# A state-space scan kernel: the skip product D*x moved from TensorE to ScalarE, the norm's root kept in PSUM, and new slots

### Which function is being tuned?

```python
B_, S_, P_, D_ = (2, 128, 64, 256); L_ = 4; DI_ = 2 * D_; DS_ = 16; DC_ = 4; DR_ = D_ // 16

def rmsnorm(x, w, eps=1e-05):
    return x * jax.lax.rsqrt(jnp.mean(x * x, axis=-1, keepdims=True) + eps) * w

def mamba_block(x, ip_w, cw, cb, xp_w, dtp_w, dtp_b, A_log, Dp, op_w):
    xz = jnp.einsum('bsd,ed->bse', x, ip_w)
    xi, z = jnp.split(xz, 2, axis=-1)
    conv = jax.lax.conv_general_dilated(xi.transpose(0, 2, 1), cw[:, None, :], (1,), [(DC_ - 1, 0)],
                                        feature_group_count=DI_) + cb[:, None]
    xi = jax.nn.silu(conv.transpose(0, 2, 1))
    dt, Bm, Cm = jnp.split(jnp.einsum('bse,fe->bsf', xi, xp_w), [DR_, DR_ + DS_], axis=-1)
    dt = jax.nn.softplus(jnp.einsum('bsr,er->bse', dt, dtp_w) + dtp_b)
    dA = jnp.exp(dt[..., None] * -jnp.exp(A_log))
    dBu = dt[..., None] * Bm[:, :, None, :] * xi[..., None]
    # scan over the tokens t: h = dA_t * h + dBu_t;  ys_t = sum over the 16 states of h * C_t
    y = ys.transpose(1, 0, 2) + xi * Dp
    y = y * jax.nn.silu(z)
    return jnp.einsum('bse,de->bsd', y, op_w)
...
for l in range(L_):
    h = h + mamba_block(rmsnorm(h, norm_w[l]), ...)
h = rmsnorm(h, final_norm_w)
# then three transformer layers (self attention, cross attention, feed forward), which the change doesn't touch
```

### What was edited?

- ScalarE starts the sums: once the gate of window n-1 has read Y, it writes D*x of window n into Y by four activations of 192 columns with a scale for each partition (SEED_SLOT = 3), and TensorE adds the 16 states' products onto that. Window 0 still multiplies by the diagonal matrices. The diagonal matrices of D are no longer spread and loaded for layers 1 to 3.
- TensorE adds nothing of window n before its slot 4 (ADDS_FROM) and then up to two states in a slot until it has caught up; the products have 8 buffers where they had 6.
- The norm's reciprocal root: ScalarE writes log and root into the PSUM bank of the mean square, and VectorE reads the root there, where both were in SBUF before.
- The slots of nearly all projections and reads move; GpSimd makes its drives 3 states ahead where it was 6, and steps*x in slot 8 where it was 10. With DIRECT_STATES empty, the new `direct` holds for the first two states of the launch alone, and the split of the drives between VectorE and GpSimd stays.

```diff
...
@@ -137,20 +137,25 @@
 LAG = 2
+ADDS_FROM = 4
+SEED_SLOT = 3
 KEEP = 4
 DRIVE_LEAD = 2
-POOL_LEAD = 6
+POOL_LEAD = 3
+DIRECT_LEAD = 6
+DIRECT_STATES = ()
+Z_FIRST = False
 POOL_STATES = (2, 4, 5, 8, 13, 14)
 KI2 = KI // 2
-ITEMS_AT = {0: [('cv', 1, 1), ('cv', 1, 0)], 2: [('xp', 1, 0), ('dt', 1, 0), ('dt', 1, 1)], 5: [('out', -1, 0)], 7: [('ms', 2, 0)], 8: [('z', 1, 0)], 9: [('z', 1, 1)], 10: [('xi', 2, 1)], 11: [('xi', 2, 0)]}
-READS_AT = {3: [('cv', 1, 0), ('cv', 1, 1)], 4: [('xp', 1, 0)], 6: [('dt', 1, 0), ('dt', 1, 1)], 8: [('out', -1, 0)], 9: [('ms', 2, 0)], 11: [('z', 1, 0), ('z', 1, 1)], 12: [('xi', 2, 1)], 15: [('xi', 2, 0)]}
+ITEMS_AT = {1: [('cv', 1, 0), ('cv', 1, 1), ('xp', 1, 0)], 2: [('dt', 1, 1)], 3: [('dt', 1, 0)], 5: [('out', -1, 0)], 6: [('ms', 2, 0)], 7: [('z', 1, 0)], 8: [('z', 1, 1)], 9: [('xi', 2, 0), ('xi', 2, 1)]}
+READS_AT = {4: [('cv', 1, 0), ('cv', 1, 1), ('xp', 1, 0)], 6: [('dt', 1, 0), ('dt', 1, 1)], 8: [('out', -1, 0)], 9: [('ms', 2, 0)], 10: [('z', 1, 0)], 12: [('z', 1, 1)], 13: [('xi', 2, 1)], 15: [('xi', 2, 0)]}
 FINAL_AT = 11
 GATE_SLOT = 4
-POOL_DTX_SLOT = 10
+POOL_DTX_SLOT = 8
 NORM_SLOT = 11
 AHEAD = 2
 SQUARE_SLOT = 9
-RATES_SLOT = 15
+RATES_SLOT = 10
 FIRST_WINDOW = -2
@@ -185,19 +190,46 @@
     return g >= POOL_LEAD and g % DS in POOL_STATES
+def direct(g):
+
+    return g < DRIVE_LEAD or DIRECT_LEAD <= g < NU * DS and g % DS in DIRECT_STATES and not by_pool(g)
+
+
+def b_in_psum(g):
+
+    return DRIVE_LEAD <= g < NU * DS and not by_pool(g) and not direct(g)
+
+
+def before_scan(g):
+
+    early = [g + DIRECT_LEAD] if g + DIRECT_LEAD >= DRIVE_LEAD and direct(g + DIRECT_LEAD) else []
+    return early + ([g + DRIVE_LEAD] if b_in_psum(g + DRIVE_LEAD) else [])
+
+
+VECTOR_ORDER = list(range(DRIVE_LEAD)) + [d for g in range(NU * DS) for d in before_scan(g)]
+VECTOR_TURN = {d: i + 1 for i, d in enumerate(VECTOR_ORDER)}
+
+
+def vector_drives(g):
+
+    return max([VECTOR_TURN[d] for d in range(g) if d in VECTOR_TURN][-DS:], default=0)
+
+
 def pool_drives(g):
     return sum(by_pool(i) for i in range(g))
-def vector_drives(g):
-
-    return g - pool_drives(g)
-
-
-def b_in_psum(g):
-
-    return DRIVE_LEAD <= g < NU * DS and not by_pool(g)
+def adds_in_slot(n, j):
+
+    if n < 0:
+        return []
+    if n == 0:
+        return [j - LAG] if j >= LAG else []
+    if j < LAG:
+        return [n * DS + j - LAG]
+    done = lambda i: n * DS + min(i + 1 - LAG, 2 * (i + 1 - ADDS_FROM)) if i >= ADDS_FROM else n * DS
+    return list(range(done(j - 1), done(j)))
 def cut(cols, step=BANK):
@@ -220,11 +252,11 @@
-        NBB, NDA, NG, NZ, NW = 10, 2, 6, 3, 2
+        NBB, NDA, NG, NZ, NW = 10, 2, 8, 3, 2
-        DD = sb("skip_diagonals", [P, 2, KI, P])
+        DD = sb("skip_diagonals", [P, KI, P])
@@ -356,21 +389,15 @@
-                    wait(sp, s_skip, 16 * (l - 1))
-                    sp.wait_ge(s_spread, 32 * l - 16)
+                    sp.wait_ge(s_spread, 16 * l)
-                    sp.dma_start(diag_slots[:, NTAP:NDIAG], a["mamba_a"][l, :, A_D:A_D + KI],
-                                 allow_slow_non_contiguous=True).then_inc(s_spread, 16)
-                    sp.wait_ge(s_spread, 32 * l + 16)
+                    sp.wait_ge(s_spread, 16 * l + 16)
-                    wait(sp, s_y, NCH * (l - 1) * DS)
-                    sp.dma_start(DD[:, l % 2, :, :].rearrange("p c m -> p (c m)"),
-                                 diag_rows[:, NTAP * P:NDIAG * P]).then_inc(s_skip, 16)
@@ -481,7 +508,7 @@
-                        pe.wait_ge(s_hn, n + 1)
+                        work.when_taken(pe, ("ms", n, 0))
@@ -526,30 +553,26 @@
                 def add_up(n, s):
                     g, length = n * DS + s, TM
-                    if s == 0:
-                        wait(pe, s_gate, n)
-                        if n // NCH:
-                            pe.wait_ge(s_skip, 16 * (n // NCH))
-                        else:
-                            pe.wait_ge(s_first, KI)
-                        if n == 0:
-                            pe.wait_ge(s_pact, 2 * KD)
+                    if s == 0 and n == 0:
+                        pe.wait_ge(s_first, KI)
+                        pe.wait_ge(s_pact, 2 * KD)
+                    if s == 0 and n:
+                        pe.wait_ge(s_seed, n)
                     pe.wait_ge(s_hc, g + 1)
                     for x, y in cut(KI * length):
-                        mm = pe.matmul(Y[:, x:y], IDENT[:, :], G[:, g % NG, x:y], start=(s == 0), stop=(s == DS - 1),
+                        mm = pe.matmul(Y[:, x:y], IDENT[:, :], G[:, g % NG, x:y], start=(g == 0), stop=(s == DS - 1),
                                        skip_group_check=True)
                     mm.then_inc(s_y, 1)
-                    if s == 0:
+                    if g == 0:
                         for c, x, y in block_cuts(length):
-                            pe.matmul(Y[:, x:y], DD[:, n // NCH % 2, c, :], XS[:, n % 2, x:y], start=False, stop=False,
+                            pe.matmul(Y[:, x:y], DD[:, c, :], XS[:, n % 2, x:y], start=False, stop=False,
                                       skip_group_check=True)
                 keep_busy(10)
                 pre_projection()
                 for n in range(FIRST_WINDOW, NU):
                     for j, items in enumerate(window_items(n, ITEMS_AT)):
-                        g = n * DS + j - LAG
-                        if g >= 0:
+                        for g in adds_in_slot(n, j):
                             add_up(g // DS, g % DS)
                         for it in items:
                             item(*it)
@@ -600,15 +623,20 @@
                         act.preload_act_table_set("silu_and_others")
                     src = work.when_full(act, (kind, n, i))
                     done = work.done((kind, n, i))
-                    if kind in ("ms", "final"):
-
-                        length = QB if kind == "final" else TM
-                        wait(act, s_fin if n == NU else s_hn, i if n == NU else n)
-                        if (n, i) == (NU, 1):
+                    if kind == "ms":
+
+                        act.activation(src[:, TM:2 * TM], src[:, 0:TM], ACT.Ln, bias=EPSC[:, 0:1]).then_inc(s_ln, 1)
+                        act.wait_ge(s_ln, n + 1)
+                        act.activation(src[:, 0:TM], src[:, TM:2 * TM], ACT.Exp, scale=-0.5).then_inc(s_rstd, 1)
+                        return
+                    if kind == "final":
+
+                        wait(act, s_fin, i)
+                        if i:
                             act.wait_ge(s_lnorm, 1)
-                        act.activation(RSTD[:, 0:length], src[:, 0:length], ACT.Ln, bias=EPSC[:, 0:1]).then_inc(done, 1)
+                        act.activation(RSTD[:, 0:QB], src[:, 0:QB], ACT.Ln, bias=EPSC[:, 0:1]).then_inc(done, 1)
                         work.when_taken(act, (kind, n, i))
-                        act.activation(RSTD[:, 0:length], RSTD[:, 0:length], ACT.Exp, scale=-0.5).then_inc(s_rstd, 1)
+                        act.activation(RSTD[:, 0:QB], RSTD[:, 0:QB], ACT.Exp, scale=-0.5).then_inc(s_rstd, 1)
                         return
                     start, length = tokens(n)
                     pair = src[:, 0:2 * length].rearrange("p (j t) -> p j t", j=2)
@@ -674,6 +704,14 @@
                         ins = act.activation(b_copy(g), BC[:, ahead % NBB, 0, 0:length], ACT.Copy)
                     ins.then_inc(s_da, 1)
+                def seed(n):
+
+                    act.wait_ge(s_gate, n)
+                    for c in range(KI):
+                        ins = act.activation(Y[:, c * TM:(c + 1) * TM], XS[:, n % 2, c * TM:(c + 1) * TM], ACT.Copy,
+                                             scale=WA[:, n // NCH % 2, A_D + c:A_D + c + 1])
+                    ins.then_inc(s_seed, 1)
+
                 act.wait_ge(s_zero, 4)
                 pre_projection()
                 for n in range(FIRST_WINDOW, NU):
@@ -683,6 +721,8 @@
                     for j, items in enumerate(window_items(n, READS_AT)):
                         if n >= 0 and j + AHEAD < DS:
                             decays(n, j + AHEAD)
+                        if j == SEED_SLOT and n >= 1:
+                            seed(n)
                         if j == SQUARE_SLOT and n == -2:
                             squares(0)
                         for it in items:
@@ -779,11 +819,12 @@
                     dve.wait_ge(s_rstd, n + 1)
                     if l:
                         dve.wait_ge(s_wa[l % 2], 16 * (l // 2 + 1))
+                    rstd = work.bank(("ms", n, 0))[:, 0:length]
                     for k in range(KD):
                         ins = dve.scalar_tensor_tensor(out=HNB[:, n % 2, k, 0:length], in0=hT[:, k, start:start + length],
-                                                       scalar=WA[:, l % 2, A_NORM + k:A_NORM + k + 1], in1=RSTD[:, 0:length],
```

(21 more changed lines are left out.)

### What does the profiler show before the change?

The page is one execution under the profiler, slowest core; times in us unless marked ns, Lnnn a source line. Parts: engine busy times, 40 slices in busy tenths (PEclk is TensorE's granted clock), DMA queues, the critical chain, the costliest instruction groups (busy, mean ns, idle before and its releaser), DMA issues.

```text
span 1212.7 us, 16858 instructions; the slowest of 8 cores (1197.0 to 1212.7 us)
## 1 busy us (share of the span) xinstructions
PE 1104.0 (91%) x5592; PEld 795.5 (66%) x5592; DVE 778.7 (64%) x992; ACT 740.2 (61%) x1797; POOL 662.8 (55%) x518
## 2 busy tenths in 40 slices
PE   8688899899899899879788889999999999999988
PEld 7566677676676676646456578555666878555676
DVE  1858998988988898888367772155563632265142
ACT  4778889879879879875366634455452233455121
POOL 0567988988898898897267621055451110055010
PEclk9888999999999899889899999999998999999898
DMA  5723422433335222220600031200011130200000
GB/s 173 145 70 103 123 71 75 99 108 118 106 59 139 78 67 74 73 72 20 223 2 1 2 139 36 104 1 1 1 40 65 48 126 1 104 1 1 0 1 9
DMA packets 45796, 81.30 MB, mean 67 GB/s; under 512 B 12560, under 2 KB 41232, under 8 KB 43536
## 3 DMA queue, kind: packets, MB, share of 16 engines
q1 hardware_dynamic: 45712, 80.24, 22.1%
HBM read 78.35 MB, written 1.90 MB: 66 GB/s over the span
## 4 chain that ended last, share of the span: by engine, by line
PE 40%; DVE 4%; ACT 3%; issue 3%; POOL 1%; DMA 0%; SPq 0%; DVEq 0%; ACTq 0%
PE PS L1364 5%; PE PS L1451 5%; PE PS L1373 5%; PE PS L1319 4%; PE PS L1390 4%; PE PS L1300 3%; PE PS L1459 3%; PE PS L1294 3%; PE PS L1308 2%; PE PS L1340 2%; ACT probs L1565 1%; PE PS L1327 1%; PE PS L1331 1%; PE PS L1284 1%; PE PS L1437 1%
## 5 line engine op out<-in xcount | busy, mean ns | idle before, releaser
L750 POOL TENSOR_TENSOR states_times_c<-drives_and_states,b_c 128x768 f32<-128x768 f32 x192 | 322.2, 1688 | 99.0 <-DVE drives_and_states L827 88.2
L827 DVE TENSOR_TENSOR_SCAN drives_and_states<-decays,drives_and_states 128x772 f32<-128x772 f32 x192 | 333.6, 1755 | 26.4 <-ACT decays L669 23.4
L539 PE MATMUL Y<-states_times_c,identity 128*128 128x512 f32 (+1 forms) x768 | 284.1, 514 | 33.0 <-DVE mamba_gates L835 21.8
L669 ACT ACTIVATE decays<-steps,minus_a 128x192 f32<-128x192 f32 x768 | 280.1, 411 | 54.6 <-DVE drives_and_states L827 53.7
L1239 POOL TENSOR_TENSOR probs<-probs,inverse_sums 128x512 f32<-128x512 f32 x160 | 162.5, 1045 | 196.7 <-DVE inverse_sums L1750 196.7
L539 PEld LDWEIGHTS Y<-states_times_c,identity 128*128 128x128 f32 x768 | 149.4, 200 | 147.2 <-issue 110.9
L1565 ACT ACTIVATE probs<-PS,minus_max 128x512 f32<-128x512 f32 x160 | 109.0, 692 | 66.4 <-DVE minus_max L1744 66.4
L814 DVE TENSOR_TENSOR drives_and_states<-steps_times_x,decays 128x768 f32<-128x768 f32 x121 | 113.6, 938 | 34.4 <-ACT decays L674 33.1
L1744 DVE TENSOR_REDUCE minus_max<-PS 128x1 f32<-128x512 f32 x160 | 99.4, 683 | 45.0 <-PE PS L1364 45.0
L742 POOL TENSOR_TENSOR drives_and_states<-steps_times_x,b_c 128x768 f32<-128x768 f32 x69 | 125.3, 1815 | 1.9 <-DVE steps_times_x L802 1.9
L1373 PEld LDWEIGHTS PS<-identity,probs 128*128 128x128 f32 x640 | 71.1, 143 | 50.7 <-issue 32.6
(11 more groups left out here) (173 smaller groups left out, 1540.9 us busy)
## 6 DMA issues: line engine op xcount, KB each, us to landing
b_c<-bc_rows SPq DMA_DIRECT2D x192, 192.0 KB, 3.1
self_weights<-self_w SPq DMA_DIRECT2D x2, 3072.0 KB, 14.7
cross_weights<-cross_w SPq DMA_DIRECT2D x2, 3072.0 KB, 10.5
ff_weights<-ff_w SPq DMA_DIRECT2D x2, 3072.0 KB, 10.0
mamba_weights<-mamba_a SPq DMA_DIRECT2D x3, 1423.0 KB, 8.2
out_weights<-out_w SPq DMA_DIRECT2D x4, 1024.0 KB, 5.1
conv_diagonals<-diagonals SPq DMA_DIRECT2D x3, 1024.0 KB, 7.5
mamba_out_weights<-mamba_b SPq DMA_DIRECT2D x4, 512.0 KB, 9.1
```

What stands on the lines that cost most here:

```text
L539: mm = pe.matmul(Y[:, x:y], IDENT[:, :], G[:, g % NG, x:y], start=(s == 0), stop=(s == DS - 1), skip_group_check=True)
L669: ins = act.activation(scanned(DAR[:, g % NDA, :], n)[:, k, 1:1 + length], DT[:, n % 2, k * length:(k + 1) * length], ACT.Exp, scale=NEGA[ ...
L750: pool.tensor_tensor(blocks(G[:, g % NG, :], n), scanned(H[:, g % DS, :], n)[:, :, 1:1 + length], BC[:, g % NBB, 1, 0:length].unsqueeze(1) ...
L827: dve.tensor_tensor_scan(H[:, s, 0:w], DAR[:, g % NDA, 0:w], H[:, s, 0:w], 0.0, ALU.mult, ALU.add).then_inc(s_scan, 1)
```

### How long did it take before?

| | |
|---|---|
| median of 3 runs | 1214.11 us (1208.75 to 1216.24) |
| the profiled execution, its own time | 1214.47 us |
| its span on the slowest core | 1212.7 us (cores 1197.0 to 1212.7) |
| first and last gate of the state-space windows | 99.3 us and 574.2 us |
| busy share of the whole span | PE 91%, PEld 66%, DVE 64%, ACT 61%, POOL 55% |

### Faster or slower?

Run time went up by 1.6%.

The changed kernel takes 1233.45 us (median of 4 runs, 1232.34 to 1233.62) beside 1213.25 us for the kernel before: the ratio is 1.0158, 95% interval 1.0125 to 1.019. It is slower by about 20 us, where 1200 us was forecast with a range of 1186 to 1215.

What follows compares the result with a forecast made beforehand. No single engine was taken to bound the kernel; VectorE and ScalarE pace each other. Terms -1.9 - 0.3 + 0.9 = -1.3 us a window, over 11 windows -14 us, so 1214 - 14 = 1200 us, range 1186 to 1215.

Steps and rivals of the forecast that it cites:

- The norm with its root in PSUM: In VectorE's stream, the norm's two operations fall to 0.45 us each, 1.9 us a window less, on the path.
- The write of D*x on ScalarE: Four activations just ahead of the silu burst, 1.5 us a window, of which 0.9 us count on the path.
- TensorE's relief: TensorE loses skip products, 1.4 us a window, and its gate wait, 1.2 us; worth about 0.3 us a window.
- GpSimd's shorter lead: In the state-space windows, GpSimd makes its drives fewer states ahead; said to cost little, with no size given.
- the sentence on the other side: Seed (D*x write) and convolution reads form one ScalarE burst, TensorE's late sums delay projections: window grows 1 us, 1225 us.
- the bursts: ScalarE falls behind at silu, softplus and table loads, so VectorE waits 4.8 us a window for decays.

### Why was the prediction wrong: the norm's gain came, and the new slots took back more?

**The norm with its root in PSUM: the size right, the way only in part.** The prediction took 1.9 us a window out of VectorE's stream for it, 21 us in all. The two operations fell from 2.8 to 0.7 us a window, and with this part of the change alone the kernel took 1199.3 us, a ratio of 0.982 (0.975 to 0.990). What made the old norm slow is seen in the timeline of the kernel before: its two operations of 192 columns, with both tensors in SBUF, took 3.29 us together and ended 0.2 us behind a GpSimd instruction that ran beside them; with the root in PSUM the pair takes 0.71 us beside such an instruction. The Trainium skill, GPSIMD Engine Reference, section 1 Specifications, says that GpSimd's SBUF interfaces are shared with VectorE, with contention for VectorE instructions that have two SBUF inputs. The traces agree: 1434 ns on average with two, 399 ns with one.

That the whole 2.1 us seemed to reach the end was partly luck. Windows of the kernel before in which TensorE's granted clock stayed at 1.00 took 42.63 us; with the root in PSUM they take 42.06, only 0.6 us less, and VectorE waits 1.7 us at the gate for TensorE where it waited 0.2. The rest came from the other windows, those of up to 46.04 us with a stretch at half clock: on the slowest core none of the nine compared is left. The prediction had no term for the clock. Why the clock stays up with the shorter norm is not shown by any run.

**The write of D*x on ScalarE: its size was right, its place on the path wrong.** Four activations cost 1.46 us a window, and 1.5 was said; the prediction put 0.9 us of them on the path. With D*x left out of all windows but the first the kernel took 1232.8 us beside 1233.5, and its gates came at the same times within 0.1 us. The write runs while VectorE scans behind the gate, and the decays that follow it can't begin until that scan has ended: the changed kernel waits 24.0 us there in a stretch of 306 us (seven windows), and 36.2 without the write.

**TensorE's relief: no gain that shows.** The skip products and the wait for the gate did go, 8.6 us of the latter in the same stretch. TensorE then waited more elsewhere: 22.8 us for the silu at x_proj's product, the one that gives B, C and the input of the steps.

**The slots: the step that failed.** The sum had no term for the moved reads and products; GpSimd's shorter lead was said to cost little, and the rest was left to the sentence on the other side. That sentence did name a burst of ScalarE with the decays' buffers empty and TensorE's late start, but at 1 us a window and 1225 us, and slower by over 1% had a chance of only 0.09. Between the kernel with the root in PSUM alone (0.982) and the changed one (1.016) lie 3.4%, 42.0 and 45.9 us a window, and the runs put them down to two moves, each of which is enough by itself to lose the norm's gain:

- ScalarE's burst one slot later. Reading the convolution's products means a table load, silu, silu of the gates and a table load; with x_proj's read behind them ScalarE makes no decays for 4.9 us, and only two states' decays are made ahead. Read in slot 3, the burst begins while VectorE still has the gate, two scans and a drive to do. In slot 4 ScalarE must first wait for the scan behind the gate to make one more state's decays, and then less than two scans are left to cover the burst: VectorE stood 4.08 us in a window of the changed kernel. Moved by one slot with nothing else changed, the reads took the kernel with the root in PSUM alone from a ratio of 0.982 to 1.021, and VectorE's gaps in slots 6 and 7 from 0.6 to 4.4 us a window.
- TensorE's sums begun late. With no sums before slot 4, TensorE has nothing to do while it waits for the silu, and then adds four states before it comes to the out product. ScalarE, strict in its order, waits for that product (17.1 us in the stretch where it was 6.6 before the change), and VectorE for the decays behind it. Begun late with nothing else changed, the sums took the kernel with the root in PSUM alone from 0.982 to 1.015, and VectorE's gaps in slots 11 to 14 from none to 3.7 us a window. Put back in time in the changed kernel, with x_proj's product behind the first two sums, they took it from a ratio of 1.0158 to 1.0015, and those gaps from 1.7 to 0.2. It is then still 2.0% above the kernel with the root in PSUM alone, with 3.8 us a window of gaps in slots 6 and 7.

So the main cause of the measured outcome is the new order, not the new work: the root in PSUM gained about 1.8%, and the new order cost about 3.4%. In the changed kernel's VectorE the late burst shows as 3.5 us of new gaps a window in slots 6 and 7 and the late sums as 1.7 in slots 11 to 14, against the kernel with the root in PSUM alone. One move of the new tables gained: VectorE's wait for TensorE's last sums at the gate, 1.6 us a window with the root in PSUM alone, is 0.2 in the changed kernel. It is as long, 1.6 us, with D*x on ScalarE and the slots of before, and gone where TensorE makes the convolution's products behind the window's last sum instead of ahead of it. This is one reason why the two costs, 3.9% and 3.3% each alone, come to 3.4% together; what else is in it was not shown. The burst's place was moved back in the changed kernel only once, with TensorE's products left too late for it, and that run (ratio 1.035) doesn't tell. D*x on ScalarE in the slots of before with the sums in time was not run, and the other slots that moved (the mean square, the projections, steps times x) were not tried one by one. GpSimd's shorter lead shows in no wait of VectorE in the changed kernel's trace.

**What a burst costs.** The profile of the kernel before showed VectorE waiting 4.8 us a window for decays, and the prediction named the bursts as the cause, yet it then priced the change by busy time. The wait at a burst is the time from its start until the next decays are ready, less the work that VectorE still has when it begins. In one window of the changed kernel that is 6.6 us (424.45 to 431.07) less 2.7 us of scans, about the 4.08 us measured. That work depends on the slot: here one slot was worth 3.8 us of gap a window.

### What carries over to other kernels?

Where engines pace each other with a lead of one or two buffers, a schedule table is itself a cost: price each burst by what its consumer still has to do when it starts, and each blocking product by what stands behind it in that engine's order. When a change bundles new work with new slots, try a part of the new work in the old slots first: here the norm's root alone was 1.8% faster, and the bundle 1.6% slower. When windows of equal work differ in length, look at the granted clock of each before you credit a saving. An operation of two SBUF tensors on VectorE beside a busy GpSimd is a candidate for moving one operand to PSUM when its mean is several times its shortest (here 1434 against 398 ns).

### What did the runs show of the hardware?

TensorE can pay twice for waiting. In a window of the changed kernel it waited 3.57 us at x_proj's product, and the clock, at its full level of 2.4 GHz until then, fell about 0.7 us after it had begun again and stood at half, 1.2 GHz, for about 10 us. The windows view around it (the clock is the number ahead of the last two):

```profile
426.00:427.00 1.00, 0.38 (x3) 0.33 (x4) 1.00 (x1) 1.00 (x5) 1.00 (x1) 1.00 0.24 91
427.00:428.00 1.00, 1.00 (x6) 0.68 (x5) 0.12 (x1) 0.98 (x3) 1.00 (x2) 0.64 0.27 103
428.00:436.00 8.00, 7.15 (x16) 4.39 (x15) 4.80 (x4) 7.94 (x18) 5.97 (x5) 0.50 0.24 80
```

The products of x_proj and of the steps took 2.14 and 2.89 us for 8 each there. The kernel with the root in PSUM alone, at a clock of 1.00, took 1.50 and 1.53:

```profile
400.21 1.50 PE L506 MATMUL work<-conv_out,mamba_weights 128*48 128x192 f32 x8
402.22 1.53 PE L512 MATMUL work<-b_c_rows,mamba_weights 16*128 16x192 f32 x8 [0.51 <-ACT b_c_rows L642]
```

Over 230 to 536 us the granted clock was 0.96 in the kernel before, 0.93 in the changed one, 0.94 with either move alone, 0.97 with the sums put back in time and 0.99 with the root in PSUM alone. So a late silu can delay TensorE by the wait and again by slower products behind it, while the out product that ScalarE needs is still to come. VectorE's gaps show it: in the changed kernel's windows with 10.2 us at half clock the gap of slot 11 is about 2.5 us, in those with 3.4 us it is 0.3. How much of the 3.4% is the clock's was not separated from the waits.

The table load took 1.28 us in every case, and the activation behind it started at once (424.45 + 1.28 = 425.73, next at 425.75). The Trainium skill, ScalarE: Activation LUTs, section What ACT_TABLE_LOAD costs, gives about 1283 ns for the load, which agrees, and about 1380 ns more for a drain, which this timeline does not show: the activation ahead of it ended at 424.44, and the load began at 424.45. By the measurement a load costs 1.28 us here.
